# Row maxima of four heads through one transpose, small VectorE steps with a PSUM side, gate steps two tiles later

**Profile.** How to read it: one execution, slowest core, us unless ns; L and a number is a source line. 1 busy time by engine, 2 the same in 40 slices (tenths; PEclk the granted TensorE clock), 3 DMA queues, 4 the chain that set the end, 5 groups by cost and what they waited for, 6 DMA issues and landing times. The chain is left out here.

```text
span 2960.1 us, 38111 instructions
## 1 busy us (share of the span) xinstructions
PE 2777.7 (94%) x12704; PEld 1828.6 (62%) x12704; DVE 2515.0 (85%) x3692; ACT 1720.9 (58%) x1877; POOL 1620.5 (55%) x999
## 2 busy tenths in 40 slices
PE   8999999999999999998999878999999999999997
PEld 6788787778887776766887644444444444444432
DVE  6989888888888897867898898989898888888967
ACT  5676666666666656565776412555555555555565
POOL 3555554555654444425565311767777777777730
PEclk9999999999999999999999977999999999999999
DMA  9999999889998877767998645999999999999951
GB/s 377 341 347 340 341 347 346 309 335 352 352 330 316 321 283 270 270 229 284 360 372 319 222 114 164 240 233 233 234 231 229 230 234 237 236 233 233 227 134 50
DMA packets 173867, 803.22 MB, mean 271 GB/s; under 512 B 18288, under 2 KB 24176, under 8 KB 108144
## 3 DMA queue, kind: packets, MB, share of 16 engines
q1 hardware_dynamic: 139296, 681.63, 64.7%
q0 software_dynamic: 32256, 117.45, 19.9%
q10 hardware_dynamic: 2128, 1.78, 0.2%
HBM read 674.96 MB, written 2.10 MB: 229 GB/s over the span
## 5 line engine op out<-in xcount | busy, mean ns | idle before, releaser
L576 DVE TENSOR_TENSOR adj_lo<-raw,adj_hi 128x2048 fp32r<-128x2048 f32 x512 | 1200.6, 2366 | 228.8 <-ACT adj_hi L377 222.1
L377 ACT ACTIVATE adj_hi<-raw 128x2048 fp32r<-128x2048 f32 x512 | 978.7, 1916 | 475.2 <-DMA raw<-adj_t_dram 301.5
L1035 ACT ACTIVATE E<-psum 128x512 f32<-128x512 f32 x1024 | 574.3, 596 | 499.6 <-PE psum L1152 371.4
L933 POOL TENSOR_TENSOR E_pair<-E 128x1024 f32<-128x1024 f32 x224 | 574.5, 2574 | 177.1 <-DVE mask_q L1265 137.8
L1286 DVE CUSTOM_DVE_ANT_0 masked<-psum,mask_q 128x512 bf16<-128x512 f32 x896 | 568.4, 685 | 71.7 <-PE psum L1115 69.8
L457 PE MATMUL psum<-adj_hi,x_hi 128*128 128x512 f32 x2048 | 588.6, 410 | 36.8 <-POOL x_lo L340 19.1
L1152 PE MATMUL psum<-Q,K 98*128 98x512 f32 x1024 | 569.0, 589 | 0.0
L464 PE MATMUL psum<-adj_lo,x_hi 128*128 128x512 f32 x2048 | 554.1, 393 | 12.2 <-DVE adj_lo L576 12.1
L460 PE MATMUL psum<-adj_hi,x_lo 128*128 128x512 f32 x2048 | 559.5, 396 | 4.1 <-issue 4.1
L457 PEld LDWEIGHTS psum<-adj_hi,x_hi 128*128 128x128 f32 x2048 | 387.1, 192 | 146.1 <-issue 42.6
L464 PEld LDWEIGHTS psum<-adj_lo,x_hi 128*128 128x128 f32 x2048 | 386.4, 189 | 101.3 <-DVE adj_lo L576 20.0
(11 more groups left out here) (157 smaller groups left out, 2092.2 us busy)
## 6 DMA issues: line engine op xcount, KB each, us to landing
raw<-adj_t_dram SPq DMA_DIRECT2D x448, 1024.0 KB, 6.8
E_sum<-E_pair POOLq DMA_DIRECT2D x224, 512.0 KB, 7.3
raw<-adj_dram SPq DMA_DIRECT2D x64, 1024.0 KB, 5.8
raw_q<-adj_dram SPq DMA_DIRECT2D x128, 512.0 KB, 6.4
raw_t<-adj_t_dram SPq DMA_DIRECT2D x128, 512.0 KB, 4.7
K<-E SPq DMA_DIRECT2D x96, 64.0 KB, 2.0
out_dram<-y SPq DMA_DIRECT2D x8, 256.0 KB, 2.3
w_sb<-weights_dram ACTq DMA_DIRECT2D x1, 960.0 KB, 9.2
```

What stands on the lines that cost most here:

```text
L377: act.activation(adj_hi[:, slot, :], raw[:, slot, :], ACT.Copy, **sums)\
L576: nc.vector.tensor_tensor(adj_lo[:, slot, :], raw[:, slot, :], adj_hi[:, slot, :].bitcast(F32), ALU.subtract)\
L933: pool.tensor_tensor(E_pair[:, q % 2, part_], E[:, q % 2, part_], E[:, 2 + q % 2, part_], ALU.add)\
L1035: act.activation(E[:, exp_slot(t), h * CHUNK:(h + 1) * CHUNK], bank(h % 2), ACT.Exp)\
```

**Starting point.**

| what | number |
|---|---|
| profiled execution, its own time | 2961.91 us |
| its span | 2960.1 us |
| busy over the span | PE 2777.7 us (94%), DVE 2515.0 (85%), ACT 1720.9 (58%), POOL 1620.5 (55%) |
| granted TensorE clock, mean | 0.97 |
| slice 1700 to 1800 us | PE 76.42 us busy, DVE 95.96, ACT 11.13, POOL 12.57 |
| slice 2250 to 2500 us | PE 235.21 us busy, DVE 215.37, ACT 131.69, POOL 182.84; DMA share 0.94 |
| chain that ended last | PE 16%, DMA 9% (E_sum<-E_pair), issue 8%, DVE 6%, POOL 2%, ACT 1% of the span |

**Computes.**

```python
q, k, v = ...                                  # n x 4 x 32, n = 4096
attn = einsum('nhc,mhc->hnm', q, k) / sqrt(C)
neg = where(adj == 0, -inf, attn)
m = max(neg, axis=-1, keepdims=True)           # one maximum per row and head
e = where(adj == 0, 0.0, exp(neg - where(isneginf(m), 0.0, m)))
denom = sum(e, axis=-1, keepdims=True)
out = einsum('hnm,mhc->hnc', e / where(denom == 0, 1, denom), v)   # n x 128
x_r = x @ Ws + bs
beta = sigmoid(concat([out, x_r, out - x_r]) @ Wb)
x = layernorm(x + beta * x_r + (1 - beta) * out)
```

**Patch.** The high and low part of the negated maximum of each head become eight columns 96 to 103 of one 128 x 104 tile, turned by one transpose instead of four. ScalarE copies these eight rows into all four heads' parts of Q. K gets a pattern in its rows 96 to 103 (ones in a head's own two rows, zeros elsewhere), made by a memset and two affine_selects a chunk on GpSimd where one memset of two rows stood. The row maxima and the logit sums live in columns of a PSUM bank. The addition of epsilon goes from VectorE to ScalarE. The tiles of divide, gate, turn, mix, rest, norm and store move by two, the gate's products by one.

```diff
+        MAX_ROW, MAX_END = 96, 96 + 2 * HEADS
-        row_max = sb("row_max", [P, HEADS])
-        spread = sb("spread", [P, HEADS, 98])
+        spread = sb("spread", [P, MAX_END])
-        COUNT_AT, XR_AT, DIVIDE_AT, GATE_AT, TURN_AT, MIX_AT, REST_AT, NORM_AT, STORE_AT = 4, 9, 8, 9, 9, 12, 13, 18, 20
+        COUNT_AT, XR_AT, DIVIDE_AT, GATE_AT, TURN_AT, MIX_AT, REST_AT, NORM_AT, STORE_AT = 4, 9, 10, 11, 11, 14, 15, 20, 22
-        part_cols = slice(0, 16)
+        part_cols, row_max_cols, logit_cols = slice(128, 144), slice(144, 148), slice(148, 152)
...
             def _(pool):
...
                 for c in range(NC):
-                    pool.memset(K[96:98, :, c * CHUNK:(c + 1) * CHUNK].bitcast(F32), 1.0).then_inc(setup_pool, 1)
-                    pool.wait_ge(setup_pool, 7 + c + 1)
+                    own = K[MAX_ROW:MAX_END, :, c * CHUNK:(c + 1) * CHUNK]
+                    pool.memset(own.bitcast(F32), 1.0).then_inc(setup_pool, 1)
+                    pool.wait_ge(setup_pool, 7 + 3 * c + 1)
+                    pool.affine_select(out=own, in_=own.bitcast(F32), compare_op=ALU.is_ge, fill=0.0, base=0,
+                                       pattern=[[-2, HEADS], [0, CHUNK]], channel_multiplier=1)\
+                        .then_inc(setup_pool, 1)
+                    pool.wait_ge(setup_pool, 7 + 3 * c + 2)
+                    pool.affine_select(out=own, in_=own.bitcast(F32), compare_op=ALU.is_ge, fill=0.0, base=1,
+                                       pattern=[[2, HEADS], [0, CHUNK]], channel_multiplier=-1)\
+                        .then_inc(setup_pool, 1)
+                    pool.wait_ge(setup_pool, 7 + 3 * c + 3)
                     if c in (0, 1):
                         rsqrt(pool, LAST_NORMS + c)
...
-                    act.activation(Q[96:98, c % 3, :, t * P:(t + 1) * P],
-                                   bank(ROW_BANK)[96:98, :].rearrange("p (h n) -> p h n", h=HEADS), ACT.Copy)\
+                    act.activation(Q[MAX_ROW:MAX_END, c % 3, :, t * P:(t + 1) * P],
+                                   bank(ROW_BANK)[MAX_ROW:MAX_END, 0:P].rearrange("p (o n) -> p o n", o=1)
+                                   .broadcast_to([2 * HEADS, HEADS, P]), ACT.Copy)\
                         .then_inc(max_read, 1)
...
+                def add_epsilon(c):
+                    act.wait_ge(moments_ready, c + 1)
+                    act.activation(norm_ve[:, 0:QT], norm_mv[:, 0:QT, 1], ACT.Copy, scale=1.0, bias=EPS)\
+                        .then_inc(variance_ready, 1)
...
-                    for h in range(HEADS):
-                        mm = nc.tensor.transpose(bank(ROW_BANK)[0:98, h * P:(h + 1) * P], spread[:, h, :],
-                                                 ident[:, :])
-                    mm.then_inc(max_done, 1)
+                    nc.tensor.transpose(bank(ROW_BANK)[0:MAX_END, 0:P], spread[:, :], ident[:, :])\
+                        .then_inc(max_done, 1)
...
-                    nc.tensor.matmul(bank(h % 2), K[0:98, h, t * P:(t + 1) * P], Q[0:98, c % 3, h, :],
+                    nc.tensor.matmul(bank(h % 2), K[0:MAX_END, h, t * P:(t + 1) * P], Q[0:MAX_END, c % 3, h, :],
                                      start=False, stop=True).then_inc(scores_done, 1)
...
                 def row_maxima(c, t, number, maxima):
 
+                    row_max = bank(ROW_BANK)[:, row_max_cols]
                     dve.wait_ge(side_read, number + 1)
+
+                    at_least(dve, counts_read, c - 1)
+                    at_least(dve, max_read, QT * c + t)
                     chain.link(nc.vector.tensor_reduce(row_max[:, :], maxima, AX.X, ALU.max))
-
-                    at_least(dve, max_done, QT * c + t)
-                    chain.link(nc.vector.scalar_tensor_tensor(spread[:, :, 96].bitcast(F32R), row_max[:, :], -2.0,
-                                                              row_max[:, :], op0=ALU.mult, op1=ALU.add))
-                    nc.vector.scalar_tensor_tensor(spread[:, :, 97], row_max[:, :], -1.0, spread[:, :, 96],
+                    chain.link(nc.vector.tensor_scalar(spread[:, MAX_ROW:MAX_END:2].bitcast(F32R), row_max[:, :],
+                                                       -1.0, None, ALU.mult))
+                    nc.vector.scalar_tensor_tensor(spread[:, MAX_ROW + 1:MAX_END:2], row_max[:, :], -1.0,
+                                                   spread[:, MAX_ROW:MAX_END:2],
                                                    op0=ALU.mult, op1=ALU.subtract).then_inc(spread_ready, 1)
...
                     chain.link(nc.vector.tensor_reduce(
-                        logits[:, :], logit_parts[:, :].rearrange("p (t h) -> p t h", h=HEADS), AX.X, ALU.add))
-                    nc.vector.tensor_tensor(logits[:, :], logits[:, :], gate_x_logits[:, QT * c:QT * (c + 1)], ALU.add)\
+                        den[:, logit_cols], logit_parts[:, :].rearrange("p (t h) -> p t h", h=HEADS), AX.X, ALU.add))
+                    nc.vector.tensor_tensor(logits[:, :], den[:, logit_cols], gate_x_logits[:, QT * c:QT * (c + 1)], ALU.add)\
                         .then_inc(gate_parts_read, 1)
```

More of the change, by code:

```diff
@@ L753, in graph_kernel @@
         y_ready = sem("y_ready")
+        moments_ready = sem("moments_ready")
         y_out = sem("y_out")
@@ L915, in _ @@
             def _(pool):
-                pool.memset(spread[:, :, :], 0.0).then_inc(setup_pool, 1)
+                pool.memset(spread[:, :], 0.0).then_inc(setup_pool, 1)
                 pool.wait_ge(setup_pool, 7)
                 for c in range(NC):
-                    pool.memset(K[96:98, :, c * CHUNK:(c + 1) * CHUNK].bitcast(F32), 1.0).then_inc(setup_pool, 1)
-                    pool.wait_ge(setup_pool, 7 + c + 1)
+                    own = K[MAX_ROW:MAX_END, :, c * CHUNK:(c + 1) * CHUNK]
[9 more added lines that the diff above has]
+                    pool.wait_ge(setup_pool, 7 + 3 * c + 3)
                     if c in (0, 1):
@@ L948, in _ @@
                     for q in range(PAIRS):
-                        if c > 0 and 2 * q == REST_AT + 1:
+                        if c > 0 and 2 * q == REST_AT + 3:
                             rsqrt(pool, LAST_NORMS + 2 + c - 1, QT)
@@ L1046, in _ @@
                                     gate(c - 1)
+                                if c > 0 and t == REST_AT + 1:
+                                    add_epsilon(c - 1)
                         if c > 0 and t == 0:
@@ L1051, in _ @@
                 gate(NC - 1)
+                add_epsilon(NC - 1)
             @block.tensor
@@ L1185, in gate_parts @@
                     pe.wait_ge(counts_read, c + 1)
+                    pe.wait_ge(spread_ready, min(QT * (c + 2) + 1, QT * NC))
                     for t in range(QT):
@@ L1197, in _ @@
                 pe.wait_ge(values_ready, NC)
-                pe.wait_ge(setup_pool, 7 + NC)
+                pe.wait_ge(setup_pool, 7 + 3 * NC)
                 for c in range(NC):
@@ L1214, in _ @@
                             count(c - 1)
-                        if c > 0 and t == DEN_AT:
+                        if c > 0 and t == DEN_AT + 1:
                             gate_parts(c - 1)
@@ L1327, in side @@
                         dve.wait_ge(side_read, number + 1)
-                        norm_begin(chain, QT, y)
+                        for t in range(QT):
+                            last = nc.vector.bn_stats(norm_stats[:, t, :], y[:, t, :])
+                        chain.link(last)
+                        for t in range(QT):
+                            last = nc.vector.bn_aggr(norm_mv[:, t, :], norm_stats[:, t, :])
+                        last.then_inc(moments_ready, 1)
                 def row_maxima(c, t, number, maxima):
+                    row_max = bank(ROW_BANK)[:, row_max_cols]
                     dve.wait_ge(side_read, number + 1)
+                    at_least(dve, counts_read, c - 1)
+                    at_least(dve, max_read, QT * c + t)
                     chain.link(nc.vector.tensor_reduce(row_max[:, :], maxima, AX.X, ALU.max))
-                    at_least(dve, max_done, QT * c + t)
-                    chain.link(nc.vector.scalar_tensor_tensor(spread[:, :, 96].bitcast(F32R), row_max[:, :], -2.0,
-                                                              row_max[:, :], op0=ALU.mult, op1=ALU.add))
-                    nc.vector.scalar_tensor_tensor(spread[:, :, 97], row_max[:, :], -1.0, spread[:, :, 96],
+                    chain.link(nc.vector.tensor_scalar(spread[:, MAX_ROW:MAX_END:2].bitcast(F32R), row_max[:, :],
+                                                       -1.0, None, ALU.mult))
+                    nc.vector.scalar_tensor_tensor(spread[:, MAX_ROW + 1:MAX_END:2], row_max[:, :], -1.0,
+                                                   spread[:, MAX_ROW:MAX_END:2],
                                                    op0=ALU.mult, op1=ALU.subtract).then_inc(spread_ready, 1)
```

**After the run.** The kernel needs nearly the same time, 0.24% more.

The change made the kernel slower by a quarter of a per cent: 2969.38 us median (2958.88 to 2976.16, 20 runs) against 2963.65 us (2951.68 to 2968.22, 20 runs) before, ratio 1.0024 with a 95% interval of 1.0014 to 1.0033.

The account below looks back on a forecast made before the run. TensorE and VectorE were taken to alternate as the loop's limit, E_sum's DMA additions close behind. From 2963.7 us, minus 30 (half of some 60 freed), plus 8 for GpSimd's set-up: about 2942 us, range 2920 to 2964.

Parts of the forecast that it names:

- VectorE's small steps lose their surplus when an operand lies in PSUM: Chunk loop: maxima, logit and epsilon steps on VectorE shed 26, 10 and 9 us, about 45 us of VectorE.
- The reading of the surplus as a wait for GpSimd: VectorE's small steps take 993 to 1419 ns instead of 170 because they wait while GpSimd adds pairs.
- One transpose for four saves 14 us of TensorE: TensorE: saves three quarters of 13.2 us for 22 of 32 turns, about 14 us in all.
- Half of the 60 us freed comes out of the time: Chunk loop: TensorE and VectorE alternate as limit, DMA sums follow closely, so 30 us of some 60 count.
- GpSimd's set-up costs 8 us: Attention's first stage: 16 affine_selects of 2 to 4 us delay a norm and VectorE's masks; 8 us lost, 10 at most likely.
- The shift of the gate's tiles costs nothing: Loop: moving the gate's tiles later was counted as nothing.
- The strongest way to the other side: DMA sums hold the loop's pace, freed time returns as E_sum waits, set-up costs 15 us: near 2972 us; no separate chance.
- the signs: Chunk loop before: E_sum additions by DMA close behind TensorE and VectorE, 9% of the chain, DMA share 0.94.

Follow-up runs that it names:

- the kernels with short sums: Kernel before and changed kernel, each adding transfer into E_sum cut from 1024 to 64 columns a partition: 2938.64 us (before) and 2912.08 us (changed).

**Why the prediction was wrong.**

The forecast was 2942 us; the kernel took 2969.38 us, 5.7 us more than before instead of 22 less. Step by step:

- **VectorE's small steps lose their surplus when an operand lies in PSUM: right.** Forecast were 45 us of VectorE's time. The maxima step went from 993 to 162 ns (32 times, 26.6 us), the logit step from 1419 to 161 ns (10.1 us), and 9.0 us of the epsilon step left VectorE for ScalarE. The reading of the surplus as a wait for GpSimd holds too: the four of its 32 runs in the kernel before that fell while GpSimd was idle took 166 ns each.
- **One transpose for four saves 14 us of TensorE: somewhat too high.** In the stretch from 2000 to 2800 us they went from 13.2 to 6.0 us for 22 turns, so about 10 us for all 32.
- **Half of the 60 us freed comes out of the time, because TensorE and VectorE alternate as the limit: this step failed.** The loop gained 10.1 us in six chunks, or 4.7 us in the trace of the changed kernel with its affine_selects left out; that kernel's time, 2959.33 us at a ratio of 0.9984 to before (0.9970 to 0.9998), says about 5 us for everything but the set-up. In the loop, GpSimd adds the exponentials of two tiles and a DMA adds that sum into E_sum, each transfer waiting for the one before on the same half of E_sum. That path was nearly as long as the other: it held 25.7% of the chain of waits before and 45.3% after. With the adding transfers cut to a sixteenth of their bytes, in both kernels, the same change gained 32.6 us in the same six chunks. So 30 us, the size put on the gain, is about what the change is worth where the transfers are short, and whole transfers take two thirds of it back or more. That the two agree is in part luck: the forecast added up freed busy time, while up to about half of the 32.6 us may be a TensorE clock that no longer fell (mean granted clock 1.00 where it was 0.98 with the same short transfers and without the change), which the forecast had no term for.
- **GpSimd's set-up costs 8 us: right in mechanism, too small in size.** It cost 13.2 us. With the affine_selects alone left out the first part of the attention went from 172.8 back to 159.2 us (159.6 before) and the time to 2959.33 us. The selects took 1.96 us each, the low end of the 2 to 4 us estimated; what was mis-sized is how VectorE's small steps fare beside them. Sixteen tensor_scalars of the norm and 16 mask steps pay 10.7 us for it, and the norm's reciprocal deviation (rstd), which GpSimd now computes behind two selects, 2.0 us.
- **The shift of the gate's tiles costs nothing: not refuted.** Alone on the kernel before it gave a ratio of 1.0011 (0.9994 to 1.0027), so a cost of up to 8 us is not excluded. VectorE's new wait for the norm's rstd, 12.3 us in the changed kernel, was 1.4 us with the shift alone, so it isn't the shift's doing by itself.
- **The strongest way to the other side was the true one**: transfers hold the loop and the set-up costs in full. It was named with 2972 us (15 us of set-up, and a gain that shrinks to some 7 us), where 13.2 us and 5 to 10 us were measured, but it was given too little weight. The profile before had the signs: a DMA share of 0.94 in the loop, and transfers the second largest part of the chain.

The main cause of the measured outcome, a slightly slower kernel, is the 16 affine_selects on GpSimd: 13.2 us in the set-up of the attention block by the traces, 10 to 12 us by the times. The loop's gain would have outweighed them (with the transfers cut, the changed kernel ran in 2912.08 us against 2938.64 us of the kernel before, 26.6 us faster, selects included), but with whole E_sum transfers it was only 5 to 10 us. Of the 27 us between forecast and time, 20 or more are that missing gain and about 5 the set-up. In the profiled pair the parts add up as +13.2 us of set-up, -10.1 us of loop, -0.2 us of rest and +2.2 us before the block, where the code is the same: +5.0 us.

**What to carry to other kernels.**

When two chains run side by side at nearly the same length, the gain from shortening one is bounded by how much shorter the other is: before crediting freed engine time, find the second chain (here a read-add-write transfer that waits for the one before it) and ask how much shorter a period it allows. Count a set-up instruction on GpSimd not by its own time but by the VectorE steps it runs beside: a block of small SBUF-to-SBUF steps can go through at one or two for each GpSimd instruction. It should then be cheaper where VectorE works from PSUM, or behind the blocks that feed the next stage; neither place was tried here.

**What the hardware showed that was not expected.**

- Eight tensor_scalars of 128 x 128, 0.34 us each when GpSimd is idle or out of the way (mean 342 ns in the loop's norm steps), took 11.71 us beside six back-to-back GpSimd instructions on only 8 partitions, and 7.65 us beside memsets on 2 partitions in the kernel before. So narrow work on GpSimd holds VectorE up too.
- The 14 plain copies of 512 KB into E_sum landed in 3.5 to 3.6 us in the kernels with short sums, while the adding transfers of the same size had a median of 7.4 us in the loop of the kernel before. Load and kind differ at once there. In the kernel before, with whole transfers, the 14 plain copies landed in a median of 3.8 us (2.9 to 5.7), about half of the adding ones' time, so most of the difference goes with the kind. These copies stand at the start of a chunk, where nothing was matched for load, so the exact price of the adding stays open.
- Waits of TensorE of 1.1 to 2.0 us for VectorE can cost more than their own length: three such waits in the loop with short sums were followed within 1.5 us by a drop of the granted clock from 2.4 to 1.2 GHz. With the longest of these waits down to 0.5 us the clock stayed at 1.00 through six chunks.
